# A skip connection moved behind the low part of the next input, and one product for the decay rows of two chunks

**Trace summary.** One profiled execution on the slowest core, in us unless ns is written; L12 is line 12 of the kernel. 1 busy time (PEld: TensorE's weight loads), 2 busy tenths in 40 slices (PEclk: granted clock), 3 DMA queues, 4 the chain that ended last, 5 costly groups with the idle time before them and its releaser, 6 DMA issues. The chain is left out here.

```text
span 3083.3 us, 57153 instructions
## 1 busy us (share of the span) xinstructions
PE 2956.6 (96%) x20956; PEld 2506.2 (81%) x20956; DVE 2222.9 (72%) x4141; ACT 1722.4 (56%) x3518; POOL 236.4 (8%) x260
## 2 busy tenths in 40 slices
PE   8999999999999999999669999999999999999999
PEld 7777777778777877877358898888988988988988
DVE  6899889899988988988675555555555555555554
ACT  5787787778778777787632332432433433423423
POOL 0111101111110111111000000000000000000000
PEclk8999999999999999999779999999999999999999
DMA  3223313322321331232421121221221221221210
GB/s 126 86 101 123 115 70 123 123 80 105 123 114 71 123 123 70 115 123 86 177 96 56 68 82 46 76 82 44 78 82 44 78 80 46 78 72 51 82 54 15
DMA packets 82280, 268.71 MB, mean 87 GB/s; under 512 B 10624, under 2 KB 12032, under 8 KB 73488
## 3 DMA queue, kind: packets, MB, share of 16 engines
q1 hardware_dynamic: 82208, 267.85, 23.3%
HBM read 183.42 MB, written 84.41 MB: 87 GB/s over the span
## 5 line engine op out<-in xcount | busy, mean ns | idle before, releaser
L1444 PE MATMUL q<-x2T_hi,fc 128*128 128x256 f32 x2048 | 518.6, 287 | 0.6 <-ACT r L1518 0.6
L1445 PE MATMUL q<-x2T_lo,fc 128*128 128x256 f32 x2048 | 507.2, 281 | 0.0
L1456 PE MATMUL q<-proj,r_hi 128*128 128x512 f32 x1024 | 407.3, 398 | 0.0
L1456 PE MATMUL q<-proj,r_lo 128*128 128x512 f32 x1024 | 404.9, 395 | 0.0
L869 DVE SCALAR_TENSOR_TENSOR acc<-raw,cw,acc 128x256 f32<-128x256 f32 x960 | 392.3, 473 | 4.6 <-ACT acc L669 3.7
L115 PE MATMUL ps_x<-xnT_hi,w_hi 128*128 128x256 f32 x1280 | 387.2, 302 | 1.5 <-DVE xnT_lo L813 1.5
L1444 PEld LDWEIGHTS q<-x2T_hi,fc 128*128 128x128 f32 x2048 | 387.5, 189 | 0.9 <-ACT r L1518 0.8
L1445 PEld LDWEIGHTS q<-x2T_lo,fc 128*128 128x128 f32 x2048 | 387.9, 189 | 0.0
L707 ACT ACTIVATE e_buf<-e_buf,cum 128x128 f32<-128x128 f32 x1024 | 325.4, 393 | 71.7 <-DMA e_buf<-acs_dram 71.7
L115 PE MATMUL ps_x<-xnT_lo,w_hi 128*128 128x256 f32 x1280 | 359.9, 281 | 0.0
L115 PE MATMUL ps_x<-xnT_hi,w_lo 128*128 128x256 f32 x1280 | 359.8, 281 | 0.0
(11 more groups left out here) (188 smaller groups left out, 6416.4 us busy)
## 6 DMA issues: line engine op xcount, KB each, us to landing
e_buf<-acs_dram SPq DMA_DIRECT2D x64, 1024.0 KB, 5.8
gate_in_dram<-zs SPq DMA_DIRECT2D x32, 1024.0 KB, 8.1
gated_dram<-y SPq DMA_DIRECT2D x64, 512.0 KB, 3.0
y_in<-gated_dram SPq DMA_DIRECT2D x32, 1024.0 KB, 6.0
z_in<-gate_in_dram SPq DMA_DIRECT2D x32, 1024.0 KB, 7.8
x_in<-x_dram SPq DMA_DIRECT2D x32, 512.0 KB, 6.1
x<-x_dram SPq DMA_DIRECT2D x32, 512.0 KB, 3.6
out_dram<-o_buf SPq DMA_DIRECT2D x64, 256.0 KB, 2.0
```

The lines of the kernel that those rows point to most:

```text
L1444: pe.matmul(dst, w, xnT_hi[:, k, :], start=(k == 0), stop=False)
L1445: pe.matmul(dst, w, xnT_lo[:, k, :], start=False, stop=False)
L1456: ins = pe.matmul(ps_d[c][:, :], t[:, f, c * P:(c + 1) * P], proj[:, f, :], start=(f == 0 and t is r_hi), stop=(f == MF - 1 and t is r_lo))
```

**Old kernel.**

- median of 3 runs: 3087.12 us (3086.8 to 3089.24)
- profiled execution, own time: 3085.11 us
- its span: 3083.3 us
- TensorE matmul busy: 2956.6 us (96%)
- VectorE busy: 2222.9 us (72%)
- ScalarE busy: 1722.4 us (56%)
- GpSimd busy: 236.4 us (8%)

**Task.**

```python
a = dtc * A
A_cs = jnp.cumsum(a, axis=2)
Lmat = jnp.exp(A_cs[:, :, :, None, :] - A_cs[:, :, None, :, :])   # causal part only
CB = jnp.einsum('bcin,bcjn->bcij', Cc, Bc)
scores = CB[..., None] * Lmat * dtc[:, :, None, :, :]
y = jnp.einsum('bcijh,bcjhp->bcihp', scores, xc)
...
y = y + jnp.einsum('bcin,bchpn->bcihp', Cc, prevs) * jnp.exp(A_cs)[..., None]
...
y = _ssd(xh, dt, A, Bm, Cm) + xh * D[:, None]      # the skip
```

**Patch.** VectorE's `finish(u, 0)`, which adds the skip `xd` to `y` of chunk 0 and signals that `y` may be stored, moves from ahead of `add_intra(u, 1, 0)` to behind `xn_low(n.ahead(1), 0)`. The turned cumulative decay of both chunks comes from one product with 32 stationary columns instead of two with 16; the row buffer has 32 partitions of 128 values instead of 16 of 256, and its copy and its store change shape with it. The bytes stored are the same.

```diff
-        acs_row = sb("acs_row", [HEADS, 2, TOK])
+        acs_row = sb("acs_row", [CH * HEADS, 2, P])
...
-                    sp.dma_start(acs_d[u.b].rearrange("c h i -> h c i"),
-                                 acs_row[:, u.b, :].rearrange("h (c i) -> h c i", c=CH)
+                    sp.dma_start(acs_d[u.b].rearrange("c h i -> (c h) i"), acs_row[:, u.b, :]
                                  ).then_inc(row_stored.sem, 16)
...
-                    for c in range(CH):
-                        ins = pe.matmul(bank[0:HEADS, (c + 1) * P:(c + 2) * P], a[:, u.b, c, :], tri[:, :],
-                                        start=True, stop=True)
-                    ins.then_inc(cum_ps.sem, 1)
+                    pe.matmul(bank[0:CH * HEADS, P:2 * P], a_u, tri[:, :], start=True, stop=True
+                              ).then_inc(cum_ps.sem, 1)
...
-                    accT = bank[0:HEADS, P:P + TOK]
+                    accT = bank[0:CH * HEADS, P:2 * P]
...
                     mask(u, 1, 1)
-                    finish(u, 0)
                     add_intra(u, 1, 0)
                     if more:
                         cum_copy(n)
                         xn_low(n.ahead(1), 0)
+                    finish(u, 0)
                     decay_state(u, 1)
```

**After the run.** Slower: a run takes 1.3% more time than it did.

The changed kernel takes 3128.85 us, median of 4 runs (3126.7 to 3130.65), against 3086.98 us before (4 runs, 3086.8 to 3089.24). The ratio is 1.0134, with a 95% interval of 1.0116 to 1.0151: slower by 42 us. The profiled execution has a span of 3127.9 us.

The account below looks back on a forecast made before the run. The prediction took a closed loop through decay rows, ScalarE, VectorE and the next skip as the bound: 1.3 to 1.7 us later in each of 31 units, 40 to 53 us on 3086.98, forecast 3130 us, range 3106 to 3146.

Parts of the forecast that it names:

- The y store moves to the end of the first low part, less 0.13 us: DMA queue: the y store, released by the moved skip, starts at about 823.7 instead of 822.04, after a shorter row copy.
- The rows are 1.3 us late, or 1.7 if they queue behind y: DMA queue: decay rows, issued after the y store, go out at about 824.4 instead of 823.14; 1.7 behind y's 512 KB.
- There is no slack on the way round: Loop from ScalarE's decays through VectorE's convolutions, last SiLU and last mask to the next skip: nothing absorbs 1.3 to 1.7 us.
- 1.3 to 1.7 us are paid in each of 31 units, 40 to 53 us: Whole closed loop, one unit per 44.9 us: the rows' delay is paid in every unit, 40 to 53 us in all.
- TensorE's gains turn into waits: TensorE: the ended bank wait (about 1 us a unit, 30.8 us in all) and shorter product save no time.
- The strongest other side, the late broadcast absorbed by ScalarE's idle time: ScalarE's idle time absorbs the late broadcast, most of TensorE's 30.8 us is saved: about 3062 us; faster given 0.09.
- The single product is worth about 0.2 us a unit on TensorE: TensorE: one decay-row product fewer saves about 0.2 us a unit, an estimate.

**Why the prediction was right.**

The forecast was 3130 us, slower, in a range of 3106 to 3146; measured were 3128.85 us, against 3086.98 us before. The main cause of the slowdown is the order of the DMA queue's program. It issues the store of y of chunk 0 ahead of the decay rows; the moved skip releases that store 1.7 us later, and so the rows, their broadcast and all of ScalarE's work on it come later in each of the 31 units that follow one another. With the rows issued ahead of that store, and nothing else of the changed kernel altered, the time was 3071.13 us, 0.65% under the kernel before, where the changed kernel is 1.34% above it.

- *The y store moves to the end of the first low part, less 0.13 us.* Right: forecast at about 4.0 us behind the unit's last mask (VectorE's last multiplication of the decay matrix in the unit), measured 4.09 us (before 2.38).
- *The rows are 1.3 us late, or 1.7 if they queue behind y.* Both were right, of different events. The rows are issued 1.3 us late (median of the units 4.77 us behind the mask for 3.47), and their broadcast 1.73 us late (7.02 for 5.29). The broadcast waits until the rows are down, and with the y store issued shortly ahead that was 2.9 us behind the y store in the kernel before, after the change and with the product alone; with the rows issued first it was 1.5 us behind the rows. The Trainium skill, "DMA: Bandwidth & Descriptors", section "Queues, rings and completion order", says that a DMA's semaphore increment lands only after every earlier write of the same DMA engine. The constant 2.9 us agrees with that; whether the rows' data or only their signal waits, no run here shows.
- *There is no slack on the way round.* Nearly right. The first convolution got a wait of 1.40 us for ScalarE and the last SiLU one of 0.86 us for VectorE in the unit shown; neither had one before. ScalarE starts 1.78 us later behind the mask and the unit is 1.64 us longer, by the medians of units between 400 and 1300 us.
- *1.3 to 1.7 us are paid in each of 31 units, 40 to 53 us.* The price of a unit was right, the sum close partly by luck. It took every unit before for one of 44.9 us. In 4 of 30 the granted clock of TensorE was 0.96 on average and the unit took 46.3 us, while after the change all units had 1.00. This, and a first unit that lost nothing (43.98 us before, 43.82 after), is most of why the 1.64 us that a unit lost at equal clock, 51 us over 31 units, became 42 us (1.35 us a unit). What lowers the clock, no run here shows.
- *TensorE's gains turn into waits.* Right: TensorE's wait for the bank that VectorE's add frees remained at 29.7 us in all, for 30.8 before, and two waits on VectorE of 16 to 20 us are new. With the rows issued first that wait is 0.3 us in all.
- *The strongest other side, the late broadcast absorbed by ScalarE's idle time.* It did not come. ScalarE's idle time ahead of the copies of z did shrink, from 73.2 to 38.0 us in all, but right behind the first of these copies stands the last SiLU, and that now waits 25.9 us for VectorE's convolutions, which the late broadcast has delayed.
- *The single product is worth about 0.2 us a unit on TensorE.* As time it is worth nothing: with the product alone the kernel took 3091.02 us, a ratio of 1.000 (0.9991 to 1.001). Nor does the shorter copy of the rows count: with it they were issued 0.15 us earlier behind the same y store, and their broadcast went out no earlier.

A rival that the prediction did not name was tested too. GpSimd's skip product of chunk 1 now runs beside the decay of the state and takes 2.82 us instead of about 1.9. It does so in the faster kernel with the rows first as well, so it isn't what costs the time here. In another order the two do cost time: with the skip moved only half as far back, ahead of the first low part, GpSimd's product started 0.44 us before the decay of the state, the decay took 2.54 us instead of 1.22, and the kernel took 3116.6 us, though VectorE hardly waited for ScalarE any more (2.0 us in all, for 56.1). With the rows alone held back in the kernel before, and its compute engines in their old order, the broadcast went out 0.62 us late, a unit at a granted clock of 1.00 became 0.63 us longer, and the kernel took 15 us more (10 to 20). In the profiles, part of its loss is that 12 of 30 units had a lower clock, instead of 4.

**What to carry to other kernels.**

Before an operation is moved to a later place on its engine, list what waits for its signal, and then what stands behind those waits in their in-order queues: a small transfer on the critical loop can be held by a large one that has time. Put the small, urgent transfer ahead of the large one. And follow a late arrival once around the unit: idle time on the way helps only if it isn't a wait for the very thing that is late. When units are compared, compare those with the same granted clock; a total mixes the change with how many units had a lower one.

**What was not expected of the hardware.**

- A small store issued about 1 us or less behind a store of 512 KB was down 2.9 us after the large one was issued (by the issue of the broadcast that waits for it), whether it followed 0.64 us, 0.94 us or 1.10 us behind; issued 2.02 us behind it, or ahead of it, it was down 1.5 us after its own issue. Issuing it a little earlier in the first case gained nothing.
- When VectorE's decay of the state (1.22 us, both inputs in SBUF) started 0.16 us ahead of GpSimd's product, the product took 2.82 us instead of 1.9, and VectorE lost nothing; where the product comes first, VectorE's next such operation takes longer: 2.95 us instead of 1.22 when it starts 0.04 us behind the product, 2.54 us when it starts 0.44 us behind. The Trainium skill, "SBUF — State Buffer", section "SBUF: two separate sides", describes this as an exclusive lock that the first to start holds for its whole instruction. The times agree with it to 0.15 us: the rest of the first operation and the whole of the second would be 2.96, 3.09 and 2.69 us.
- In a unit of the kernel before that took 46.28 us, the granted clock of TensorE was 0.50 (1.2 GHz) from 420 to 423 us and 1.00 (2.4 GHz) behind it. TensorE was busy throughout these 3 us, and for 1.87 of the 2.65 us ahead of them. Such units were 4 of 30 before and 12 of 30 with the rows held back; the changed kernel and the one with the rows issued first had none. Why, no run here shows.
